# Expert weights of the second chunk spread over the partitions by DMA instead of TensorE

## What was changed

The second chunk takes its weights by DMA as the first does. The turned rows of tiles 4 to 7 of tokens go through a second PSUM bank and a second copy to `comb_rows`, are stored to `shares[1]`, and are read back expert by expert into the same places once the first chunk has used them. The eight spreading products, their selector `sel_exp` and its copy on VectorE go; gelu works in place in four PSUM banks in both chunks; the turn of the weights on TensorE and their copies on ScalarE stand at tile 15 in place of 16.

```diff
-ROUTE_AT = (10, 11, 16)
+ROUTE_AT = (10, 11, 15)
...
-        COMB_B, UP_B, RESULT_B, TURNED_B = (1, 4), (6, 7), (0, 5), (2, 2, 3)
-        FIRST_UP_B, ROWS_B = (6, 7, 1, 4), 7
+        UP_B, RESULT_B, TURNED_B = (6, 7, 1, 4), (0, 5), (2, 2, 3)
+        ROWS_B = {0: 7, 2: 2}
...
             for e in range(E):
-                sp.dma_start(share(e), shares[e].partition_broadcast(P)).then_inc(shares_in[e], 16)
+                sp.dma_start(share(e), shares[0, e].partition_broadcast(P)).then_inc(shares_in[e], 16)
+
+            sp.wait_ge(rows_done, 2)
+            sp.dma_start(shares[1], comb_rows[:, 1, :]).then_inc(shares_stored, 16)
+            sp.wait_ge(shares_stored, 32)
+            for e in range(E):
+                sp.wait_ge(mid_done, 2 * e + 2)
+                sp.dma_start(share(e), shares[1, e].partition_broadcast(P)).then_inc(shares_in[e], 16)
...
-                    if r == 0:
-                        pe.wait_ge(v_done, 2 * UNITS)
-                        for i, t in enumerate(tiles):
-                            ins = turn(bank(ROWS_B)[0:E, i * P:], [one1[:, t, :]])
-                        ins.then_inc(rows_turned, 1)
+                    for i, t in enumerate(tiles):
+                        ins = turn(bank(ROWS_B[r])[0:E, i * P:], [one1[:, t, :]])
+                    ins.then_inc(rows_turned, 1)
...
-                if n < FT + 2:
-                    after(pe, mid_done, n - 3)
-                if n > FT + 1:
-                    pe.wait_ge(gelu_done, n - 1)
-                three(bank(UP_B[n % 2] if c else FIRST_UP_B[n % 4]), w_ffn[:, W1_HI + f * P:W1_HI + (f + 1) * P],
+                after(pe, mid_done, n - 3)
+                three(bank(UP_B[n % 4]), w_ffn[:, W1_HI + f * P:W1_HI + (f + 1) * P],
...
-                if n % 2 == 0 and f > 0 and c:
-                    spread_weights(n // 2)
...
-                    if r == 0:
-                        act.wait_ge(rows_turned, 1)
-                        act.wait_ge(sums_done, UNITS - 3)
-                        copy(comb_rows, bank(ROWS_B)[0:E, :]).then_inc(rows_done, 1)
+                    act.wait_ge(rows_turned, r // 2 + 1)
+                    act.wait_ge(sums_done, UNITS - 3)
+                    copy(comb_rows[:, r // 2, :], bank(ROWS_B[r])[0:E, :]).then_inc(rows_done, 1)
...
-                dve.wait_ge(in_exp, 16)
-                dve.wait_ge(v_filled, 2 * UNITS)
-                v.tensor_copy(sel_exp, exp_raw).then_inc(sel_exp_done, 1)
...
-                if n < FT:
-                    dve.wait_ge(shares_in[n // 2], 16)
-                    v.tensor_tensor(mid[:, n % BUF, :], bank(FIRST_UP_B[n % 4]), share(n // 2),
-                                    ALU.mult).then_inc(mid_done, 1)
-                else:
-                    dve.wait_ge(cb_filled, n // 2 - E + 1)
-                    v.tensor_tensor(mid[:, n % BUF, :], act_out[:, n % BUF, :], bank(COMB_B[n // 2 % 2]),
-                                    ALU.mult).then_inc(mid_done, 1)
+                e = n // 2 % E
+                dve.wait_ge(shares_in[e], 16 * (n // FT + 1))
+                v.tensor_tensor(mid[:, n % BUF, :], bank(UP_B[n % 4]), share(e), ALU.mult).then_inc(mid_done, 1)
```

More of the change, by code:

```diff
@@ L167, in build @@
         o_sb = sb("o_sb", [P, 2 * O_GROUPS, NQ])
-        shares = nc.dram_tensor("shares", [E, CH], F32, kind="Internal").ap()
+        shares = nc.dram_tensor("shares", [CHUNKS, E, CH], F32, kind="Internal").ap()
         recips = nc.dram_tensor("recips", [B - 1, HEADS, NQ], F32, kind="Internal").ap()
@@ L244, in build @@
         combT = flat(c_parts[:, 0, :, :])
-        sel_exp = flat(c_parts[:, 1, :, :])
         b2_hi = x_parts[:, 0, 0, 0:D]
         b2_lo = x_parts[:, 0, 1, 0:D]
-        act_out = e_buf[:, 0, 0:BUF * CH].rearrange("p (n t) -> p n t", t=CH)
         mid = e_buf[:, 0, BUF * CH:2 * BUF * CH].rearrange("p (n t) -> p n t", t=CH)
-        comb_rows = flat(key_sum[0:E, 0, :, :])[:, 0:CH]
+        comb_rows = flat(key_sum[0:E, 0, :, :]).rearrange("p (c t) -> p c t", t=CH)
         def share(e):
@@ L348, in build @@
         b2_done = sem("b2_done")
-        sel_exp_done = sem("sel_exp_done")
         w12_hi_done = sem("w12_hi_done")
         w12_lo_done = sem("w12_lo_done")
-        cb_filled = sem("cb_filled")
         rows_turned = sem("rows_turned")
@@ L420, in _ @@
             sp.wait_ge(rows_done, 1)
-            sp.dma_start(shares, comb_rows).then_inc(shares_stored, 16)
+            sp.dma_start(shares[0], comb_rows[:, 0, :]).then_inc(shares_stored, 16)
             sp.wait_ge(shares_stored, 16)
@@ L701, in _ @@
                 slot(n)
[L703 to L711, removed]
             def up(n):
@@ L773, in _ @@
             pe.wait_ge(b2_done, 1)
-            pe.wait_ge(sel_exp_done, 1)
             pe.wait_ge(exp_done, 4 * UNITS)
@@ L790, in _ @@
                     route(2, 2)
-                if n == FT + 1:
-                    spread_weights(E)
                 if n == SPREAD_AT[1]:
@@ L976, in gelu @@
                 act.wait_ge(up_done, n + 1)
-                if n < FT:
-                    dst = src = bank(FIRST_UP_B[n % 4])
-                else:
-                    act.wait_ge(mid_done, n - BUF + 1)
-                    dst, src = act_out[:, n % BUF, :], bank(UP_B[n % 2])
-                nc.scalar.activation(dst, src, ACT.Gelu,
+                nc.scalar.activation(bank(UP_B[n % 4]), bank(UP_B[n % 4]), ACT.Gelu,
                                      bias=b1_sb[:, f:f + 1]).then_inc(gelu_done, 1)
```

## What the kernel has to compute

```python
def _moe_forward(hidden_states, router_w, w1, b1, w2, b2):   # S, B, H, F, E, K = 256, 2, 128, 256, 8, 2
    x = hidden_states.reshape(T, h)
    logits = jnp.einsum('th,eh->te', x, router_w)
    topk_logits, topk_idx = jax.lax.top_k(logits, K)
    probs = jax.nn.softmax(topk_logits, axis=-1)
    combine = jnp.zeros((T, E), dtype=x.dtype)
    combine = combine.at[jnp.arange(T)[:, None], topk_idx].add(probs.astype(x.dtype))
    hmid = jnp.einsum('th,efh->etf', x, w1) + b1[:, None, :]
    hmid = jax.nn.gelu(hmid, approximate=False)
    y = jnp.einsum('etf,ehf->eth', hmid, w2) + b2[:, None, :]
    out = jnp.einsum('eth,te->th', y, combine)
# ...
x = x + _L0_xattn_ref(_layernorm(x), ctx_1024, ...)
x = x + _L0_ffn_ref(_layernorm(x), ...)                      # 4 x 256 = 1024 tokens
```

## Baseline

| what | before |
|---|---|
| time of the runs, median | 282.19 us |
| profiled execution | 281.78 us, its span 280.0 us |
| TensorE (PE) busy | 270.2 us, 97% |
| VectorE (DVE) busy | 215.7 us, 77% |
| GpSimd (POOL) busy | 201.6 us, 72% |
| ScalarE (ACT) busy | 164.0 us, 59% |
| TensorE's granted clock | full in all 40 slices |

### Profiler output for the unedited kernel

The page is one execution under the profiler, slowest core; times in us unless marked ns, Lnnn a source line. Parts: engine busy times, 40 slices in busy tenths (PEclk is TensorE's granted clock), DMA queues, the critical chain, the costliest instruction groups (busy, mean ns, idle before and its releaser), DMA issues.

```text
span 280.0 us, 6312 instructions
## 1 busy us (share of the span) xinstructions
PE 270.2 (97%) x2503; PEld 206.6 (74%) x2503; DVE 215.7 (77%) x364; ACT 164.0 (59%) x248; POOL 201.6 (72%) x153
## 2 busy tenths in 40 slices
PE   7898899999999999999999999999999999989994
PEld 7786677677767769676867876776887688858882
DVE  5999775969668698748499983899969998964543
ACT  1766966555666954455556326555555465758782
POOL 2357989879698787667579875448695767869881
PEclk9999999999999999999999999999999999999999
DMA  6990000000060000402600000150000800000101
GB/s 208 339 317 2 0 4 0 2 0 2 2 153 2 0 2 0 152 2 81 151 0 2 2 0 2 36 119 2 0 2 8 295 4 0 4 0 0 39 2 37
DMA packets 12061, 13.83 MB, mean 49 GB/s; under 512 B 1208, under 2 KB 9848, under 8 KB 11776
## 3 DMA queue, kind: packets, MB, share of 16 engines
q1 hardware_dynamic: 11760, 13.30, 16.6%
q10 hardware_dynamic: 272, 0.13, 0.2%
HBM read 12.84 MB, written 0.59 MB: 48 GB/s over the span
## 4 chain that ended last, share of the span: by engine, by line
PE 72%; POOL 12%; DVE 6%; issue 4%; ACT 3%; DMA 1%; POOLq 1%; DVEq 0%; ACTq 0%
PE ps L522 20%; PE ps L541 19%; POOL w_split L1478 10%; PE ps L441 8%; PE ps L442 7%; PE ps L443 7%; PE ps L586 4%; PE ps L562 3%; PE ps L447 2%; POOL rstd L1384 1%; DMA cT_all<-ctx_in 1%; DVE e_buf L1317 1%; ACT xT_all L814 1%; ACT e_buf L851 1%; DVE stats L1030 1%
## 5 line engine op out<-in xcount | busy, mean ns | idle before, releaser
L1394 POOL TENSOR_TENSOR half_sum<-e_buf 128x512 f32<-128x512 f32 x64 | 92.6, 1469 | 40.2 <-DVE e_buf L1091 40.0
L851 ACT ACTIVATE e_buf<-ps 128x1024 f32<-128x1024 f32 x64 | 63.6, 1026 | 55.4 <-PE ps L522 55.4
L1091 DVE TENSOR_SCALAR e_buf<-e_buf 128x1024 f32<-128x1024 f32 x64 | 61.9, 989 | 33.6 <-ACT e_buf L851 33.6
L522 PE MATMUL ps<-q_sb,k_rot 32*128 32x256 f32 x1024 | 64.5, 387 | 0.7 <-ACT q_sb L835 0.7
L522 PEld LDWEIGHTS ps<-q_sb,k_rot 32*128 32x128 f32 x1024 | 49.3, 184 | 14.5 <-issue 10.6
L541 PE MATMUL ps<-e_buf,v_sb 128*64 128x256 f32 x512 | 58.8, 382 | 0.2 <-issue 0.2
L541 PEld LDWEIGHTS ps<-e_buf,v_sb 128*64 128x64 f32 x512 | 35.8, 137 | 21.3 <-issue 5.6
L1478 POOL TENSOR_TENSOR w_split<-e_buf,w_split 128x512 fp32r<-128x512 f32 x31 | 39.6, 1290 | 13.0 <-ACT w_split L989 12.3
L1402 POOL TENSOR_TENSOR key_sum<-half_sum 128x512 f32<-128x512 f32 x30 | 42.3, 1431 | 3.2 <-PE ps L562 2.2
L989 ACT CAST w_split<-e_buf 128x512 fp32r<-128x512 f32 x32 | 19.7, 615 | 12.0 <-DVE e_buf L1317 11.3
L841 ACT COPY v_sb<-ps 128x512 f32<-128x512 f32 x32 | 18.6, 588 | 10.4 <-PE ps L443 8.8
(11 more groups left out here) (148 smaller groups left out, 492.5 us busy)
## 6 DMA issues: line engine op xcount, KB each, us to landing
o_scaled<-recips SPq DMA_DIRECT2D x6, 512.0 KB, 6.2
w_ffn_raw<-w_t SPq DMA_DIRECT2D x2, 1024.0 KB, 5.3
w_ffn_raw<-shares SPq DMA_DIRECT2D x4, 256.0 KB, 3.6
e_buf<-shares SPq DMA_DIRECT2D x4, 256.0 KB, 5.4
cT_all<-ctx_in SPq DMA_DIRECT2D x1, 768.0 KB, 8.3
e_buf<-wk SPq DMA_DIRECT2D x1, 512.0 KB, 4.2
e_buf<-wq SPq DMA_DIRECT2D x1, 512.0 KB, 5.0
e_buf<-wv SPq DMA_DIRECT2D x1, 512.0 KB, 6.0
```

The lines of the kernel that those rows point to most:

```text
L522: ins = mm(bank(h)[:, (kt % 2) * NQ:(kt % 2 + 1) * NQ], k_rot[rows, n % 2, half, kt * P:(kt + 1) * P], q_sb[rows, n % 2, half, :], start=( ...
L851: nc.scalar.activation(e_at(n, r)[:, 2 * i:2 * i + 2, :, :].rearrange("p h k q -> p (h k q)"), flat(ps[i][:, :, :]), ACT.Exp, scale=SCALE) ...
L1091: v.tensor_scalar(e, e, E_MIN, E_MAX, ALU.max, ALU.min).then_inc(clip_done, 1)
L1394: ins = nc.gpsimd.tensor_tensor(half_sum[:, r, heads, :], e[:, heads, 0, :], e[:, heads, 1, :], ALU.add)
```

## A guess before measuring

TensorE paced the second chunk before; now late weights move GpSimd's tile 16 to about 256.2 us, and 14 x 1.30 us puts tile 30 1.1 us later (2 us at TensorE's pace). Taking 1.3 us, it predicted 283.5 us (281.8 to 284.7).

## Timing with the edit

The edit cost 0.59% of the run time.

The kernel with the change takes 283.77 us (median of 11 runs, 283.26 to 285.46), the kernel before 282.14 us beside it (11 runs, 281.75 to 283.33): 1.63 us more, a ratio of 1.0059 with a 95% interval of 1.0044 to 1.0074.

A forecast was written before the change was run, and what follows sets the result against it.

The forecast's parts named there:

- The first weights arrive at about 254.7 us, 3.5 us after tile 16 was multiplied before.: Second chunk's start: rows at about 249.9 us, plus 1.5 us store and 3.3 us read; TensorE runs dry.
- The pace can then fall to about 1.30 us, set by GpSimd.: Second chunk, tiles 16 to 30: without eight spreading products (3.2 us busy), a tile takes about 1.30 us, not 1.48.
- the alternative in the prediction: Second chunk: TensorE at about 1.36 us a tile holds the pace, and tile 30 comes 2 us later, not 1.1.
- Moving the turn to tile 15 doesn't help much.: Turn of the second chunk's weights: little help, as TensorE waits at tile 15 for the same VectorE chain.
- The prediction's way to a faster kernel: Second chunk's weights: store and read in about 3 us, not 4.8; stall under 2 us; 281.4 us; faster: chance 0.15.

## Afterwards

### Why the prediction was right, and which step of it missed

The prediction was 283.5 us (281.8 to 284.7), with slower as the likeliest outcome; measured were 283.77 us.

The main cause is the wait for the second chunk's weights. When its reads took the first chunk's rows instead (wrong weights, but no turn, copy or store to wait for), with all else of the change in place, the kernel took 280.72 us, 3.05 us less than with the change. What the change gains stands behind that: without the wait it is 1.4 us faster than before. The kernel before with six of its eight spreading products left out took 280.98 us, 1.1 us less, so the gain is there without any DMA. That 3.05 less 1.4 us gives the measured 1.6 us proves nothing by itself, since both are counted from the same run. The traces give both a second time: GpSimd's subtraction for tile 16, the second chunk's first, starts 9.04 us after the weights' last step on VectorE with the wait and 5.97 us after it without (3.07 us), and the 15 subtractions from there take 19.69 and 19.92 us in place of 21.95 before.

Step by step:

- "The first weights arrive at about 254.7 us, 3.5 us after tile 16 was multiplied before." It was priced from the first chunk's transfers and held in each part. From the weights' last step on VectorE: turns and copies 2.86 us (2.9 in the prediction), the store up to the first read's issue 1.49 us (1.5), from there to the first multiplication 3.27 us (3.3). GpSimd's tile 16 came 9.04 us after that step in place of 5.64: 3.40 us more.
- "The pace can then fall to about 1.30 us, set by GpSimd." The size held; that GpSimd sets it throughout did not. After the stall GpSimd's 15 subtractions took 19.69 us or 1.31 us each, in place of 21.95 us. The saving of 2.26 us is a little under the predicted 14 x (1.48 - 1.30) = 2.5 us. But 1.31 us is a mean of two paces: the first six tiles started 1.25 us apart and the last nine 1.36 us apart, with TensorE busy for 8.00 of 8.00 us and its six products of a tile as long. That is the pace of the alternative in the prediction, TensorE at 1.36 us a tile, which throughout would have been 20.4 us for 15 tiles. It is luck that the mean of the two lies at 1.30.
- "Moving the turn to tile 15 doesn't help much." This step missed; the turn is the transposition of the weights into rows on TensorE. TensorE does wait for the same VectorE chain, 1.68 us in place of 0.3, and the turn itself comes no earlier. But on ScalarE the copies of the turned rows then stand ahead of one gelu and one conversion. With the turn put back at tile 16, the store was issued 1.13 us later, VectorE waited 6.04 us for the weights in place of 5.00, and the kernel took 285.99 us (285.20 in its quickest and profiled run, with a span 1.1 us longer than the changed kernel's). TensorE's longer wait at the turn cost nothing that shows in the changed kernel, since TensorE waits for tile 16 afterwards in any case: the two waits add up to 3.4 us with the turn at tile 15 and to 3.3 us with it at tile 16.
- The prediction's way to a faster kernel, a lone store and read landing in about 3 us, did not happen: they took 1.49 + 3.27 = 4.76 us on otherwise quiet queues. The read alone takes that long: in the run that read the first chunk's rows, where the eight reads were issued apart from each other, each landed 3.0 to 3.7 us after its issue.

The stretch from the weights' last step to the last subtraction accounts for 1.14 us of the change, the time shows 1.63 us. About 0.24 us more lies outside the span (time less span is 2.04 us in the median with the change and 1.80 us before). The remaining 0.25 us stay open. The start of the kernel can hide them: in six profiles of kernels with nearly the same attention, the weights' last step ended between 247.0 and 248.0 us.

The Trainium skill bears on this in "DMA: Bandwidth & Descriptors", section "Anatomy of one DMA — SWDGE (gpsimd) path": for transfers issued by GpSimd it gives a fixed part of about 2.0 us, mostly the confirmation that the last byte has landed. Here SyncE issues them, and the 16 KB store was through 1.46 us after its issue, less than that figure; no run here splits the 1.46 us into parts.

### What to carry to other kernels

In this kernel, spreading a row over the partitions through DRAM paid only when nothing had to wait for it: the store and the first read took 4.8 us behind 2.9 us of turns and copies, while the product that they replace issued in about 0.23 us. From the weights' last step to the first multiplication it was 7.62 us this way and 4.21 us with the product. Count from the moment at which the source is ready to its first consumer, and compare that with the work that stands between; here a gain of 1 to 2 us in pace did not pay for an uncovered round trip. A mix (products for the first tiles, DMA for the later ones) is a thing to try, not tried here. The Trainium skill's "DMA: Bandwidth & Descriptors", section "Rules for kernel authors", says to issue a DMA early and wait on it late; the run in which the second chunk's reads were issued early (with the wrong weights) agrees, with 280.72 us against 283.77.

On a path like this one, the place of a copy in a busy engine's program counts in full: two ScalarE copies of 0.57 us, put in the other order so that the rows went first, moved GpSimd's tile 16 0.52 us closer to the weights' last step, and the kernel took 283.27 us in place of 283.77.

### What was not expected

GpSimd's pace is not one number. With its work waiting after the stall, its subtractions, 1.295 us each by the page of the profile, started 1.25 us apart for the first tiles and 1.36 us apart from 264.5 us on; in the run without the stall it was the same, 1.25 us up to tile 21 and 1.36 us for the last nine. So the stall is not the reason. The 1.36 us are what TensorE's six products of a tile take; that starts can be closer than the listed 1.295 us may come from the spans on GpSimd, which are rough; this was not tried.

The start of the kernel varies by 1 us from profile to profile, and transfers that land at different times go with it: the attention's value weights (`wv`) landed 6.0 us after their issue in the profile before and 7.3 us in that of the changed kernel, while with the rows copied first they landed after 6.1 us and the weights' last step ended at 247.13 us. A difference of two single profiles is therefore counted here from a common event, the weights' last step, and not from the span's start.
